# Scatters, sums, row loads and weight casts put at other steps in a state-space and expert layer

**Profiler page.** One profiled execution on the slowest core, in us unless ns is written; L12 is line 12 of the kernel. 1 busy time (PEld: TensorE's weight loads), 2 busy tenths in 40 slices (PEclk: granted clock), 3 DMA queues, 4 the chain that ended last, 5 costly groups with the idle time before them and its releaser, 6 DMA issues.

```text
span 2556.5 us, 29182 instructions; the slowest of 8 cores (2527.8 to 2556.5 us)
## 1 busy us (share of the span) xinstructions
PE 1566.9 (61%) x7736; PEld 760.3 (30%) x7736; DVE 1915.2 (75%) x1558; ACT 1568.9 (61%) x2879; POOL 350.8 (14%) x302
## 2 busy tenths in 40 slices
PE   3634345454554645545746576756688867579995
PEld 1211111111122211112322233234354533246662
DVE  1397999998969999999899999989798973310003
ACT  5645666555669667567876786686577744234443
POOL 0000000000000400000013011002644410212220
PEclk9856677776677877667868888879899988789997
DMA  9499465567776554682313145233467735979975
GB/s 198 136 142 153 84 108 96 92 120 151 170 166 139 69 123 107 110 188 78 115 33 96 60 150 192 80 104 129 141 226 234 246 136 190 251 244 313 304 250 209
DMA packets 83119, 391.91 MB, mean 153 GB/s; under 512 B 21354, under 2 KB 30186, under 8 KB 55176
## 3 DMA queue, kind: packets, MB, share of 16 engines
q0 software_dynamic: 26272, 183.69, 33.8%
q1 hardware_dynamic: 56680, 206.28, 25.8%
HBM read 420.42 MB, written 123.64 MB: 213 GB/s over the span
## 4 chain that ended last, share of the span: by engine, by line
issue 31%; PE 23%; DMA 18%; DVE 14%; ACT 11%; POOL 1%; SPq 1%; DVEq 1%; ACTq 0%; POOLq 0%
PE ps_y L1637 6%; DVE abv L1155 5%; PE ps_c L1685 5%; PE ps_a L1666 4%; DVE hv L1144 4%; DMA scr_y<-ysc,sinfo 4%; PE ps_f L1547 3%; DMA xt<-x 3%; PE ps_f L1585 3%; ACT abv L1441 3%; DMA bcrep<-scr_bc 2%; DMA wr<-scr_out 2%; DMA scr_x<-xt 1%; DMA wa<-scr_e 1%; PE ps_f L1561 1%
## 5 line engine op out<-in xcount | busy, mean ns | idle before, releaser
L1144 DVE TENSOR_TENSOR_SCAN hv<-abv 128x2056 f16<-128x2056 f16 x256 | 1136.6, 4440 | 69.2 <-ACT abv L1441 51.1
L1441 ACT ACTIVATE abv<-ds,kc 128x512 f16<-128x512 f16 x1024 | 654.4, 711 | 69.6 <-DVE hv L1144 51.1
L1637 PE MATMUL ps_y<-abv,km 128*128 128x512 f16 x1024 | 359.5, 487 | 509.4 <-DVE abv L1155 509.1
L1134 DVE TENSOR_TENSOR abv<-ds,bcrep 128x2048 f16<-128x2048 f16 x256 | 309.3, 1208 | 34.8 <-DVE ds L1129 15.8
L1155 DVE TENSOR_TENSOR abv<-hv,bcrep 128x2048 f16<-128x2048 f16 x256 | 312.0, 1219 | 9.1 <-DMA bcrep<-scr_bc 9.1
L1637 PEld LDWEIGHTS ps_y<-abv,km 128*128 128x128 f16 x1024 | 103.5, 112 | 697.7 <-issue 654.4
L1547 PE MATMUL ps_f<-xlnT,wr 128*128 128x512 bf16 x896 | 253.8, 438 | 32.7 <-ACT zr L1323 15.0
L1029 DVE BATCH_NORM_STATS2 bst<-ps_f 128x6 f32<-128x512 f32 x6 | 4.2, 698 | 301.5 <-PE ps_f L1707 294.2
L1685 PE MATMUL ps_c<-wa,hT 128*128 128x512 bf16 x800 | 199.8, 403 | 45.1 <-DMA wa<-scr_e 25.8
L1407 ACT ACTIVATE hT<-ps_a,b 128x256 bf16<-128x256 f32 x304 | 126.0, 470 | 118.6 <-PE ps_a L1666 116.5
L1419 ACT ACTIVATE ysc<-ps_c,sinfo 128x512 bf16<-128x512 f32 x120 | 81.4, 686 | 123.5 <-PE ps_c L1685 69.1
(11 more groups left out here) (230 smaller groups left out, 1935.4 us busy)
## 6 DMA issues: line engine op xcount, KB each, us to landing
wa<-scr_e POOLq DMA_DIRECT2D x68, 1024.0 KB
scr_e<-e_w POOLq DMA_DIRECT2D x30, 2048.0 KB
wr<-scr_in SPq DMA_DIRECT2D x24, 1024.0 KB
bcrep<-scr_e SPq DMA_DIRECT2D x20, 1024.0 KB
bcrep<-scr_bc SPq DMA_DIRECT2D x32, 512.0 KB, 12.6
xt<-x SPq DMA_DIRECT2D x30, 512.0 KB, 6.0
wr<-scr_out SPq DMA_DIRECT2D x14, 1024.0 KB
wa<-scr_e SPq DMA_DIRECT2D x12, 1024.0 KB, 26.5
```

Of the source, the lines that this page charges most:

```text
L1134: v.tensor_mul(bv[:, step % 2, :, 2:T + 2], wdt[:, s_ % 2, :].unsqueeze(1).broadcast_to((128, 4, T)), brep[:, 4 * j:4 * j + 4, :]).then_in ...
L1144: v.tensor_tensor_scan(hv[:].rearrange("p n t -> p (n t)"), av[:, step % 2].rearrange("p n t -> p (n t)"), bv[:, step % 2].rearrange("p n ...
L1441: inst = s.activation(av[:, step % 2, n, 2:T + 2], dtv[:, s_ % 2, :], ACT.Exp, scale=k_a[:, g, 4 * j + n:4 * j + n + 1])
L1637: inst = t.matmul(YB[:], k_eyh, bv[:, step % 2, n, 2:T + 2], start=False, stop=(j == 3 and n == 3))
```

**Starting point.**

| | us |
|---|---|
| time, median of two runs | 2,561.6 (2,560.6 to 2,562.6) |
| the profiled execution, its own time | 2,558.1 |
| its span, slowest core | 2,556.5 (cores: 2,527.8 to 2,556.5) |
| VectorE busy | 1,915.2 (75%) |
| ScalarE busy | 1,568.9 (61%) |
| TensorE matmul busy | 1,566.9 (61%) |
| GpSimd busy | 350.8 (14%) |
| scans on VectorE (256) | 1,136.6 |

**Task.**

```python
def attn(x):                                   # LayerNorm(x) comes in
    x_, z = split(x @ in_proj_w)               # 2048 channels each
    x_ = silu(causal_conv4(x_) + conv_b)
    B, C, dt = split(x_ @ x_proj_w)            # 16, 16, 1
    dt = softplus(dt * dt_w + dt_b)
    h = exp(dt * A) * h + dt * x_ * B          # scan over 2048 rows, 16 states a channel
    y = (sum_n h * C + x_ * D) * silu(z)
    return y @ out_proj_w
def ffn(x):                                    # LayerNorm(x) comes in
    probs = softmax(x @ router_W)              # 15 experts
    cw = top 3 of probs, the rest 0
    routed = sum_e cw[e] * (relu(x @ eW1[e] + eb1[e]) @ eW2[e] + eb2[e])
    return relu(x @ sW1 + sb1) @ sW2 + sb2 + routed
x = x + LayerNorm(attn(LayerNorm(x)))
x = x + LayerNorm(ffn(LayerNorm(x)))
```

**Patch.** The twelve scatters of a part are put at steps of their own in threes (two steps apart for the first and the third part, one step for the second; the last part's stay together). The first half's sums of blocks 0 and 1, which stood at steps 261 and 272, go to 281 and 282, in a row with the others, and the order of their PSUM banks becomes that of the second half; two waits that the early sums made necessary go. Loads for blocks 4 to 7 are put one step earlier behind their forerunners. The first two row loads of the second part go from steps 13 and 14 to 1 and 2. The casts of steps 61, 65, 77 and 81 are left out there, so that the row of casts ends at step 149 in place of 133.

```diff
 def comb_steps():
-        out[(0, b)] = (LAST + 5 if b == 0 else UNITS[S14].at[("w2", 1, 1)] if b == 1
-                       else UNITS[E0].at[("mT", 0)] - 8 + b)
+        out[(0, b)] = UNITS[E0].at[("mT", 0)] - 8 + b
...
 def make_plan():
-            p.put(p.pool, a + 5 + (q < NQ), "scatter", q - 1)
+            for b in range(4):
+                p.put(p.pool, a + 6 + b * (1 + q % 2) if q < NQ else a + 5, "scatter", q - 1, b)
...
-        first = (h, b) == (0, 0)
-        p.put(p.act, s + 1 + first, "norm4", h, b)
+        p.put(p.act, s + 1, "norm4", h, b)
...
         def banks(h, b):
-            return ((CB, FB, AB) if h == 0 else (FB, CB, AB))[b % 3]
+            return (FB, CB, AB)[b % 3]
...
 def sp_prog
-                    if r_ in ((21, 22, 23, 25) if q_ else (13, 14, 17, 19)):
+                    if r_ in ((21, 22, 23, 25) if q_ else (1, 2, 17, 19)):
                         load_xt(n_xt)
...
 def pool_prog
-            def scatter(q):
-                h, b0 = q // 2, 4 * (q % 2)
+            def scatter(q, tb):
+                h, b = q // 2, 4 * (q % 2) + tb
...
-                for b in range(b0, b0 + 4):
-                    for k in range(3):
-                        g.indirect_dma_start(scr_si[h], ...)
-                if q % 2 == 1:
+                for k in range(3):
+                    g.indirect_dma_start(scr_si[h], ...)
+                if b == 7:
                     g.wait_ge(d_sc, 24 * 16 * (h + 1))
                     g.dma_start(sinfo[:, h], ...)
...
-                if step % 4 == 1 and 8 < step and n_cast < 32:
+                if step % 4 == 1 and 8 < step and step not in (61, 65, 77, 81) and n_cast < 32:
                     ...
                     g.dma_start(scr_e[e, wi], src).then_inc(d_ce[n_cast >= 2], 16)
...
 def w2
-                    if i == S14:
-                        t.wait_ge(v_out, 1)
...
 def comb
-                done = (S14 if b == 0 else E0) if h == 0 else len(UNITS)
+                done = E0 if h == 0 else len(UNITS)
                 if b >= 3:
                     t.wait_ge(v_out, 8 * h + b - 2)
-                if b < 3 or h == 0 and b == 3:
+                elif ps is CB:
...
-            soon = LAST + 2 if b < 2 else UNITS[S14].at[("w1", 0)] if b < 4 else comb_steps()[(h, b - 4)] + 5
+            soon = LAST + 2 if b < 2 else UNITS[S14].at[("w1", 0)] if b < 4 else comb_steps()[(h, b - 4)] + 4
             put_moe(soon if h == 0 else last_z.at[("w2", 1, 1)] + 2, "xc", h, b)
             put_moe(soon if h == 0 else END1 + 3, "cg", h, b)
             put_moe(s_ + 3, "out", h, b)
```

More of the change, by code:

```diff
@@ L911, in scatter @@
                 g.wait_ge(v_slot, q + 1)
-                for b in range(b0, b0 + 4):
-                    for k in range(3):
-                        g.indirect_dma_start(scr_si[h], bass.IndirectOffsetOnAxis(sli[:, h, k, b:b + 1], 0),
-                                             info[:, k, b, :], None).then_inc(d_sc, 16)
-                if q % 2 == 1:
+                for k in range(3):
+                    g.indirect_dma_start(scr_si[h], bass.IndirectOffsetOnAxis(sli[:, h, k, b:b + 1], 0),
+                                         info[:, k, b, :], None).then_inc(d_sc, 16)
+                if b == 7:
                     g.wait_ge(d_sc, 24 * 16 * (h + 1))
@@ L982, in pool_prog @@
                     elif task[0] == "scatter":
-                        scatter(task[1])
+                        scatter(task[1], task[2])
         def dve_prog(v):
@@ L1690, in comb @@
                 ps = banks(h, b)
-                done = (S14 if b == 0 else E0) if h == 0 else len(UNITS)
+                done = E0 if h == 0 else len(UNITS)
                 if b >= 3:
                     t.wait_ge(v_out, 8 * h + b - 2)
-                if b < 3 or h == 0 and b == 3:
[L1696 to L1701, removed]
+                elif ps is CB:
+                    t.wait_ge(a_cev, 4 * done)
+                elif ps is AB:
+                    t.wait_ge(a_relu, 4 * done)
+                elif h == 0:
+                    t.wait_ge(a_fev, od.f[("x3T", NQ - 1, 3)] + 1)
                 t.wait_ge(d_xc[b], 48 * h + 32)
@@ L1926, in build_program @@
         for h in range(2):
-            put_moe([s_ for s_ in plan.pool for t_ in plan.pool[s_] if t_ == ("scatter", 2 * h + 1)][0], "cw", h)
+            put_moe([s_ for s_ in plan.pool for t_ in plan.pool[s_] if t_ == ("scatter", 2 * h + 1, 0)][0], "cw", h)
         for tb in range(2, 4):
```

**Forecast.** VectorE sets the pace up to 2,098 us, then routing, first-half sums and the experts' first weights; only waits can change. 10 + 5 + 3 + 10 = 28 us off 2,561.6 gives 2,534 us, range 2,508 to 2,565.

**Effect.** Faster: a run takes 1.2% less time than it did.

The changed kernel takes 2,530.3 us (median of two runs, 2,526.8 and 2,533.8) against 2,561.6 us: 0.9877 of the time before, 95% interval 0.9834 to 0.9920, so 31 us less. In some executions the cores of one die show a lower granted clock and the time is a few per cent longer; the ratios of this document leave those out. The profiled execution took 2,526.8 us, its slowest core 2,525.0 us.

The account below looks back on a forecast made before the run.

Parts of the forecast that it names:

- Casts: Broadcast behind step 60, 36.7 us of the chain: 6 us won without casts at 61 and 65, 3 given back.
- Early rows: Row loads of 26.1 and 18.5 us amid the weight casts: two of four rows there long before, 5 us won.
- Scatters: Step 217: twelve scatters in GpSimd's queue delay a weight load TensorE awaits 12.3 us; in threes, 10 us won.
- Sums: First half's sums, blocks 6 and 7 waiting 16.4 and 12.2 us for rows: start 6 us sooner, 10 us won.
- The way to a slower time: Tail: four exposed loads of some 8 us replace two, adding 16 us or more; rest wins nothing, giving 2,578 us.

**Why the prediction was right, and where its terms were not.**

The forecast was 2,534 us and 28 us of gain; measured were 2,530.3 us and 31 us, 0.9877 of the time before (0.9834 to 0.9920). That only waits could be won, and in which four places, was right. The main cause of the gain is the casts, those of steps 77 and 81 above all. With the four casts moved alone the mean over the eight cores fell by 18.6 us (with these two alone by 14.8), with the sums moved alone by 12.3, with the scatters in threes alone by 6.8. In the time of the slowest core, the metric, the parts lie closer: 0.9947 of the time before for the four casts (0.9914 to 0.9979), 0.9952 for the two (0.9923 to 0.9982), 0.9956 for the sums (0.9930 to 0.9981) and 0.9969 for the scatters (0.9932 to 1.0006), so that by it alone casts and sums cannot be ranked. The product of the three parts, 0.9947 x 0.9956 x 0.9969 = 0.9872, agrees with the whole effect, but its noise is too wide to show that the early rows brought nothing; the steps show that. The total came out within 4 us partly by luck: the casts were counted at least 11 us too low and the early rows 5 us too high.

- *Casts, counted 6 us won at steps 61 and 65 and 3 us given back.* This is the term that was furthest off: it priced the broadcast behind step 60 and left out steps 77 and 81, though the chain before held the two transfers beside them. Measured, as mean of the eight cores: 6.7 us at steps 66 and 67, and 16.3 us at steps 80 and 81, where in the trace before a store of rows behind the first cast landed after 19.1 us and a load behind the second after 17.1 us, ScalarE waited 13.6 us for the rows and the scan 12.9 us for ScalarE. Given back were 5.9 us at steps 144 to 147, but unevenly: with the casts moved alone two cores took 18 and 24 us in step 145 where the rest took 10. Since the metric is the slowest core, a mean gain of 18.6 us became one of 14.6.
- *Early rows, counted 5 us.* The gain was there, and twice as large: steps 16 and 17 fell from 26.0 to 15.8 us. What the forecast missed is what the rows displace. In the profiled execution, in three of eight cores they pushed a load of 32 KB behind the casts of the output weights, TensorE waited 35.5 us for it, and step 9 took 35 us in place of 6.9; as mean this is 10.7 us, which takes the whole gain, and the slowest core is one of the three. With the rows issued behind that load the kernel took 0.9807 of the time before (0.9765 to 0.9849), against 0.9877 as changed; step 9 took 6.9 us in seven cores and 8.7 in the eighth, but in two cores the next small load, now behind the rows, cost 12 and 26 us.
- *Scatters, counted 10 us.* The mechanism was right: the twelve scatters, from 1,790.0 to 1,816.5 us in the trace before, and two stores of results behind them stood ahead of a weight load issued at 1,819.0. Step 219 fell from 22.7 to 9.1 us in every core, 3.7 us came back at steps 222 to 224, 10 us net; alone they brought 0.3% of the time, some 8 us, with an interval that reaches nothing.
- *Sums, counted 10 us.* Right, and in the place that was named: the last shared unit ends 10.7 us sooner (6 were counted), the row of sums itself shrank by 0.9 us. Alone they brought 0.44%, some 11 us. That SyncE's queue, held by early outputs, and not the early sums' own work on the engines, is the larger share of it is not shown: in core 7 before, SyncE's queue stood 36.5 us in two waits for outputs of the sums behind the scan (2,090 to 2,200 us) and after for none, but the two were not tried apart.
- *The way to a slower time, four exposed loads in place of two, 16 us more in the tail.* It did not come. In core 7 TensorE waited 13.0, 2.4, 6.1 and 1.6 us for the four, 23.1 us in all, since the loads went out in pairs (at 2,160.8 and 2,165.5, and at 2,182.8 and 2,189.7 us) and the second of a pair was waited for little. And the kernel before paid for three exposed loads, not two: 10.8, 16.4 and 12.2 us, together 39.4.

That the engines serve the queues in turn, one packet each, is how the packet records read in the run with four more casts at steps 91 to 115. The Trainium skill says so too: its page "DMA: Bandwidth & Descriptors", section "Queues, rings and completion order", has each engine go round the queues that hold work, a whole packet at a time. The trace agrees as to the turns: 16 packets of 256 bytes beside 16 of 32 KB in five of six slices of 5 us, with 4.8 us to a packet of 32 KB.

**What to carry to other kernels.**

Before moving a load or a store to an earlier or a "quiet" place, look for what is issued next on the same queue and for what big transfers of another queue are in flight there: price each load beside them by its packets per engine times the time of the other queue's packet (here eight times 4.8 us, where 34 were measured), not by its bytes. Read the gain per core and per step as well as in the mean: a race of half a microsecond between two queues, lost in three cores of eight, cost in the mean what the early rows had won (10.7 against 10.2 us), and the slowest core was one that lost it. In the chain of waits, price each transfer that ran beside the thing that moves, not the longest: a store of 19 us and a load of 17 us beside two of the moved casts were worth 16 us, a broadcast of 37 us near the other two at most 7.

**What the runs showed of the hardware that was not expected.**

A load's size says little of how long it takes beside a cast in DRAM. Beside casts with packets of 32 KB, 4.6 to 4.9 us each, a load of 32 KB in packets of 256 bytes was waited for until 1,062.9 us after an issue at 1,017.5, in the kernel that had four casts more at steps 91 to 115; its packets alone took 34 us, turns of the other queue nearly all of it: eight to an engine, with seven packets of 4.8 us between them. In the changed kernel TensorE stood until 208.6 us for a small load issued at 144.3, behind two row loads of 512 KB: the first row load's packets went out from 146 to 150 us, as the casts' packets of 32 KB began, and then came, one turn in each 4.5 to 4.8 us, the second row load's eight to an engine and the small load's eight, until 207 us. Issued half a microsecond before the casts, the same loads cost no wait.

With casts of weights one each four steps (about 30 us) steps 88 to 127 took 295.0 us, 7.4 a step. With four more casts among them, so that some stand two steps (14 us) apart, the same stretch took 356.4 us: the casts followed each other without a gap, and the small load that each fourth step wants took longer than those four steps. The granted clock does not explain it: three of the four executions that the ratio counts had granted clocks of 0.794 to 0.809 in every core and took 2,584.1 to 2,597.0 us, where the kernel before took 2,546.4 to 2,566.0 in that round. The fourth, the profiled one, took 2,622.2 us at 0.770 to 0.787 in cores 4 to 7, so its total holds some clock too; but the stretch took 344 to 363 us in cores 0 to 3, at 0.789 to 0.802, as well.
